# A decoder kernel on one core: the first 64 row maxima of masked attention are moved from the start of their own stage into the stage before it

## The chip, the cores and the metric

The kernel runs as one program on one core of one Trainium2 chip. The metric is the device time of one execution in microseconds (us); the median of a few runs is given. Inside a core five engines work side by side, each through its own list of instructions in order: TensorE (PE; its weight loads are shown apart as PEld), VectorE (DVE), ScalarE (ACT), GpSimd (POOL) and SyncE (SP), which here issues nearly all DMA transfers. They wait for one another by semaphores alone.

## The reference, cut to what matters

The reference is a decoder of two layers on `x` of shape (4, 512, 256). Each of its six blocks ends as `x = layernorm(x + block(x))`. The blocks are dilated attention, a two-way attention with a context, a mixture of eight experts, a decaying recurrence, masked attention and a gated feed-forward. The change lies between the fourth and the fifth. The fifth is:

```
Q = split_heads(q @ W_q + b_q)          # q is x, 16 heads of 16
K = split_heads(k @ W_k + b_k)          # k and v are the context
V = split_heads(v @ W_v + b_v)
scores = einsum('bhqd,bhkd->bhqk', Q, K) / sqrt(16)
scores = where(mask == 0, -1e9, scores)
attn = softmax(scores, axis=-1)
out = einsum('bhqk,bhkd->bhqd', attn, V) ... @ W_o + b_o
```

The softmax needs the maximum of every row of scores ahead of the exponentials. For one batch these are 4 tiles of 128 queries times 16 heads, 64 units; a unit is the 128x512 scores of one tile and head.

## The kernel before

The program goes through stages, one after another, each closed by a barrier of all engines (`Stage`, line 34). Two of them matter here.

**The settling stage** (`settle_and_project`, line 1970). It sums the expert outputs of each of the four batches (`take`), normalises them (the "N" norms), runs the recurrence (`rotate` on POOL, `recur` on DVE, `sums` on PE, `add` on DVE), normalises again (the "R" norms) and projects: keys K0 to K3 from the context, queries Q0 to Q3 from the normalised `x`. Each projection (`project` on PE) is split into a high and a low f16 part (`high` on ACT, `low` on DVE), and SP stores both in HBM (`store`). PE turns each normalised batch by transposes (`turn_x`). The order of all this is written out by hand, engine by engine: on PE `sums(2)`, `turn_x("N3")`, `project("K3")`, `project("Q1")`, `turn_x("R2")`, `sums(3)`, `project("Q2")`, `turn_x("R3")`, `project("Q3")` end the stage; on DVE `recur(2)`, `low("K3")`, `add(2)`, `low("Q1")`, `recur(3)`, `add(3)`, `low("Q2")`, `low("Q3")`. The accumulators are eight PSUM banks in four pairs; the pair `bias_bank` is written for the last time by `biases(3)` and read for the last time in `take(3)`.

**The stacks.** For the masked scores each batch needs its queries and keys in another layout, read back from HBM into SBUF by eight transfers of 256 KB (`Stacks.load`, line 214). There are two such pairs of buffers. Pair 0 is there from the settling stage on, and SP fills it with batch 0 behind the stores of K3. Pair 1 is only allocated for the masked stage.

**The masked stage** (`masked_attention`, line 2302). At its start SP loads weights, biases, the context of batch 0, the edges and stacks of pair 1 and the context of batch 1. PE and DVE go through the 64 maxima of batch 0: PE makes a unit's scores in one of three banks (line 2387), DVE adds the mask and takes the row maximum (line 2511). Then PE turns the maxima (line 2393), ACT copies them, SP sends them as one more row into stack 0 (`row`, line 2353), PE and DVE make the values (lines 2404 and 2517), and four turns follow, one a batch. A turn has 16 steps of four scores (lines 2415 and 2416 on PE, the exponential on ACT at line 2487), and from its third step on, n = 2, it mixes in the 64 maxima of the next batch. So at n = 2 PE waits for the next batch's stacks (`stacks.wait_loaded`). In turn 0 these are pair 1, asked for at the start of the stage; in turns 1 and 2 they are asked for when the turn before has made its last score.

Of the kernel before, what the change touches and what calls it, by code (L numbers as in the profile page):

```python
# [14 lines left out]
P = 128  # L15
# [1951 lines left out]
TURNED = ("N0", "N1", "R0", "N2", "R1", "N3", "R2", "R3")  # L1967
PROJECTED = ("K0", "K1", "K2", "Q0", "K3", "Q1", "Q2", "Q3")

def settle_and_project(nc, k, w, m, y_slots, stacks, masks, ready_dram, halves, q_dram, k_dram):  # L1970

# [3 lines left out]
    with Stage(nc) as ctx:  # L1975
# [37 lines left out]
        @block.sync  # L2013
        def _(sp):
            def load_ctx(i):
                sp.dma_start(cb[:, i % 2, :, :], w["ctxT"][:, :, batch_cols(i)]).then_inc(ctx_loaded[i % 2].sem, 16)

            def store(name):
                n, i = PROJECTED.index(name), int(name[1])
                dst = q_dram if name[0] == "Q" else k_dram  # L2020
                for j in range(KD):
                    rows = slice(j * P, (j + 1) * P)
                    sp.wait_ge(hi_ready.sem, hi_ready.at(n, j + 1))
                    sp.dma_start(dst[0, rows, batch_cols(i)], hi[:, n % 2, j, :]).then_inc(stored[n % 2].sem, 16)
# [12 lines left out]
            stacks.set_edges(sp, k["edges"], 0)  # L2037
            store("K0")
            load_ctx(2)
            store("K1")  # L2040
            load_ctx(3)
            store("K2")
            store("Q0")
            store("K3")
            sp.wait_ge(stored[0].sem, stored[0].at(0, 16 * 2 * KD))
            sp.wait_ge(stored[1].sem, stored[1].at(1, 16 * 2 * KD))
            stacks.load(sp, 0, 0)
            for name in ("Q1", "Q2", "Q3"):
# [41 lines left out]
        def _(pe):  # L2090
# [86 lines left out]
        @block.scalar
        def _(act):
# [42 lines left out]
        def _(dve):  # L2221
# [68 lines left out]
            low("Q0")  # L2290
            take(3)
            recur(2)
            low("K3")
            add(2)
            low("Q1")
            recur(3)
            add(3)
            low("Q2")
            low("Q3")

def masked_attention(nc, k, w, stacks, mask_q, mask_k, halves):


    with Stage(nc) as ctx:
        def sb(name, shape, dt=F32):
            return ctx.enter_context(nc.sbuf_tensor(f"c_{name}", shape, dt))

        wv, wo, bv, bo = sb("wv", [P, KD, D]), sb("wo", [P, KD, D]), sb("bv", [P, D]), sb("bo", [P, D])
        mine_loaded = ctx.semaphore("c_mine_loaded")
        cb = sb("cb", [P, 2, KD, SEQ])  # L2310
        ve = sb("ve", [P, TILES, H, 2 * DH])
        mx = sb("mx", [P, TILES, H], F16)
        masked = sb("masked", [P, 2, SEQ])
# [13 lines left out]
        INVERT = {TILES * (g + 1) + 1: g for g in range(QUADS - 1)}  # L2327
        TURN_BACK = max(INVERT) - 1
        v_banks = (banks[1], banks[0])
        loaded = [Signal(ctx, nc, f"c_loaded{n}", 16) for n in range(2)]  # L2330
        v_done = Signal(ctx, nc, "c_v_done", TILES)
        v_kept = Signal(ctx, nc, "c_v_kept", TILES)
        s_done = Signal(ctx, nc, "c_s_done", NA)
        s_max = Signal(ctx, nc, "c_s_max", NA)
        m_turned = Signal(ctx, nc, "c_m_turned", 1)
        m_kept = Signal(ctx, nc, "c_m_kept", 1)
        m_row = [Signal(ctx, nc, f"c_m_row{n}", 16) for n in range(2)]
# [7 lines left out]

        @block.sync
        def _(sp):
            def load(i, half):
                sp.dma_start(cb[:, half, :, :], w["ctxT"][:, :, batch_cols(i)]).then_inc(loaded[half].sem, 16)

            def row(i, half):
                sp.wait_ge(m_kept.sem, m_kept.at(i, 1))
                sp.dma_start(stacks.q[half][MAX_ROW:ROWS, :, :], mt[:, :]).then_inc(m_row[half].sem, 16)

            for tensor, name in ((wv, "xw_v"), (bv, "xb_v"), (wo, "xw_o"), (bo, "xb_o")):
                sp.dma_start(tensor[(slice(None),) * len(tensor.shape)], w[name]).then_inc(mine_loaded, 16)
            load(0, 0)
            stacks.set_edges(sp, k["edges"], 1)
            stacks.load(sp, 1, 1)
            load(1, 1)  # L2360
            row(0, 0)
            sp.dma_start(halves["wh"][:, :], halves["high_dram"][:, 0:FFN_EARLY]).then_inc(early_loaded, 16)
            sp.dma_start(halves["scale"][:, :, :], w["ffn_scale"]).then_inc(early_loaded, 16)
            with sp.Fori(0, B // 2 - 1) as two:
                for half in range(2):
                    row(two * 2 + (half + 1), 1 - half)
                    sp.wait_ge(t_done.sem, t_done.at(two * 2 + half, NS))
                    stacks.load(sp, two * 2 + (half + 2), half)
# [12 lines left out]
        def _(pe):
# [79 lines left out]
                    values(i + 1, 1 - half)  # L2461
                tail.tensor_out(pe, i)

            stacks.wait_edges(pe, 0)
            stacks.wait_loaded(pe, 0, 0)
            for u in range(NA):
                maximum(0, 0, u)
            turn_maxima(0)
            stacks.wait_edges(pe, 1)
            pe.wait_ge(mine_loaded, 64)  # L2470
            values(0, 0)
            all_batches(pe, turn)
            norm.tensor(pe, B - 1, (u_bank, misc))

# [28 lines left out]

        @block.vector
        def _(dve):
            def maximum(i, u, first=False):
                t, h = u // H, u % H
                if u >= 2 or not first:
                    wait_first(dve, s_max.sem, s_max.at(i, u - 1), k["passed"])
                wait_first(dve, s_done.sem, s_done.at(i, u + 1), k["passed"])  # L2510
                dve.tensor_tensor_reduce(masked[:, u % 2, :], banks[u % MAX_BANKS][:, :], mask_q[:, t, :], 1.0, MASKED, ALU.add, ALU.max,  # L2511
                                         mx[:, t, h:h + 1]).then_inc(s_max.sem, 1)
# [206 lines left out]
def decoder(nc, w, out):  # L2719

    with Stage(nc) as ctx:
# [42 lines left out]
        def from_mixture_on(m, y_slots):  # L2764
            with ExitStack() as late:
                with Stage(nc) as cross:
                    stacks = Stacks(cross, nc, "c", q_dram, k_dram, 2)
                    stacks.allocate(cross, nc)
                    masks = cross.enter_context(nc.sbuf_tensor("c_masks", [P, 2, TILES, SEQ], F16))
                    settle_and_project(nc, k, w, m, y_slots, stacks, masks, ready_dram, halves, q_dram, k_dram)  # L2770
# [3 lines left out]
                    masked_attention(nc, k, w, stacks, masks[:, 0, :, :], masks[:, 1, :, :], halves)  # L2774
# [70 lines left out]
```

## Time and profile before

| | us |
|---|---|
| median of 3 runs (lowest to highest) | 1700.71 (1699.34 to 1703.17) |
| the profiled execution, its own time | 1694.84 |
| its span, first to last instruction | 1693.1 |
| first maximum's matmul of the masked stage, after the start of the span | 989.31 |
| first score of n = 2 in turn 0 | 1040.54 |

PE is busy 84% of the span, DVE 53%, ACT 33%. These shares are means over stages with different limits. Times in the rows are microseconds from the start of the span. A row of a timeline gives start, length, engine, line, operation, out<-in, shapes and count, and in brackets how long the engine had idled before and what ended that. The column PEclk is TensorE's granted clock as a share of 2.4 GHz: 1.00 is 2.4 GHz, 0.50 is 1.2 GHz.

### The profile page before, as it was taken

The numbers are of one execution on the slowest core, as the hardware profiler recorded it, in microseconds if no ns is written. First come the engines' busy times: TensorE is split into PE (matmuls) and PEld (weight loads), VectorE is DVE, ScalarE is ACT, GpSimd is POOL, SyncE is SP. The second block draws the span as 40 slices with busy tenths as digits, with TensorE's granted clock in tenths as the row PEclk, the third lists the DMA queues.
The fourth block names the chain that finished last, engine by engine and source line by source line (L and its number), as shares of the span: only waits on it lengthen the run. The fifth ranks groups of instructions, "written<-read, shape, count | busy, mean of one in ns | idle before, by whom it ended". The sixth has DMA issues, their size and how long they took to land. (4 is left out here: it accounts for less than half of the span.)

```text
span 1693.1 us, 25439 instructions
## 1 busy us (share of the span) xinstructions
PE 1422.8 (84%) x8870; PEld 834.9 (49%) x8899; DVE 904.2 (53%) x2069; ACT 552.0 (33%) x975; POOL 254.2 (15%) x240
## 2 busy tenths in 40 slices
PE   7679999499991899999544679989899689999997
PEld 4346565256651789898333413333333235353544
DVE  3544452255557666665577566747472153635453
ACT  1023336123333333333213204536465422212221
POOL 1020000000002356550562100000000000101000
PEclk9879989799995899999767857979799899999999
DMA  6985210343304355540430671050500130000000
GB/s 157 192 189 78 69 45 2 113 155 100 99 25 174 90 178 186 186 141 27 142 96 25 78 116 76 1 63 1 63 1 1 40 164 0 13 0 12 0 12 12
DMA packets 75727, 132.24 MB, mean 78 GB/s; under 512 B 8627, under 2 KB 54444, under 8 KB 74476
## 3 DMA queue, kind: packets, MB, share of 16 engines
q1 hardware_dynamic: 65500, 114.58, 26.7%
q0 software_dynamic: 3744, 10.23, 2.3%
q10 hardware_dynamic: 6384, 6.10, 1.0%
q8 instruction: 63, 1.03, 0.3%
q14 instruction: 36, 0.29, 0.1%
HBM read 94.85 MB, written 35.65 MB: 77 GB/s over the span
## 5 line engine op out<-in xcount | busy, mean ns | idle before, releaser
L2511 DVE CUSTOM_DVE_ANT_0 c_masked<-c_bank,c_masks 128x512 f32<-128x512 f32 x256 | 165.6, 688 | 74.7 <-PE c_bank L2387 74.0
L2487 ACT ACTIVATE c_probs<-c_score 128x512 f32<-128x512 f32 x256 | 145.5, 602 | 109.2 <-PE c_score L2416 102.5
L1699 PE MATMUL e_h<-e_xh,m_w 128*128 128x256 f16 x736 | 127.2, 276 | 1.4 <-DVE e_xl L1798 1.4
L1711 PE MATMUL e_y<-m_w,xT 128*128 x1104 | 124.1, 273 | 0.8 <-issue 0.8
L2704 DVE CAST f_high<-f_hf 128x512 bf16<-128x512 f32 x96 | 44.4, 463 | 144.7 <-ACT f_hf L2685 143.7
L2387 PE MATMUL c_bank<-c_ks,c_qs 65*128 65x512 f16 x256 | 112.8, 446 | 8.1 <-PEq L48 5.9
L801 DVE TENSOR_REDUCE a_mx<-a_max 128x4 f16<-128x512 f32 (+2 forms) x192 | 79.3, 463 | 71.6 <-PE a_max L587 70.8
L1711 PEld LDWEIGHTS e_y<-m_w,xT 128*128 128x128 f16 x1104 | 107.8, 98 | 13.8 <-issue 1.3
L2415 PE MATMUL c_score<-c_masks,ident 128*128 128x512 f16 x256 | 100.8, 394 | 10.9 <-DMA c_ks<-k_parts 10.3
L775 ACT ACTIVATE a_probs<-a_score 128x512 f32<-128x512 f32 x112 | 67.1, 599 | 123.5 <-PE a_score L620 123.5
L1699 PE MATMUL e_h<-e_xl,m_w 128*128 128x256 f16 x368 | 101.7, 276 | 0.0
L2685 ACT ACTIVATE f_hf<-f_bank,f_scale 128x512 f32<-128x512 f32 x64 | 44.0, 687 | 174.1 <-PE f_bank L2626 174.1
L2416 PE MATMUL c_score<-c_qs,c_ks 66*128 66x512 f16 x256 | 100.3, 392 | 0.0
L2626 PE MATMUL f_bank<-f_high,f_wh 128*128 128x512 bf16 x248 | 94.0, 379 | 5.6 <-DVE f_low L2706 5.6
L2626 PE MATMUL f_bank<-f_low,f_wh_late 128*128 128x512 bf16 x256 | 97.0, 379 | 0.6
L2626 PE MATMUL f_bank<-f_low,f_wh 128*128 128x512 bf16 x256 | 97.0, 379 | 0.4
L1754 ACT ACTIVATE e_hf<-e_h,e_b_in 128x256 f32<-128x256 f32 x184 | 77.3, 471 | 55.7 <-PE e_h L1699 55.2
L2626 PE MATMUL f_bank<-f_high,f_wh_late 128*128 128x512 bf16 x244 | 92.5, 379 | 0.0
L1699 PEld LDWEIGHTS e_h<-e_xh,m_w 128*128 x736 | 73.0, 99 | 10.8 <-issue 1.8
L2427 PE MATMUL c_u<-c_probs,c_ve 128*32 128x512 f32 x512 | 72.4, 640 | 2.7 <-ACT xT L162 2.7
L2706 DVE TENSOR_TENSOR f_low<-f_hf,f_high 128x512 bf16<-128x512 f32 x96 | 68.8, 717 | 3.3
L1811 DVE TENSOR_TENSOR xT<-e_hf,xT 128x512 f16<-128x512 f32 x92 | 66.3, 721 | 3.2
(373 smaller groups left out, 2556.1 us busy)
## 6 DMA issues: line engine op xcount, KB each, us to landing
e_raw<-in_ffn_w SPq DMA_DIRECT2D x32, 352.0 KB, 4.0
m_w<-in_moe_w SPq DMA_DIRECT2D x20, 512.0 KB, 4.1
y_slots<-e_y ACTq DMA_DIRECT2D x23, 256.0 KB
ffn_high<-e_raw_high SPq DMA_DIRECT2D x32, 176.0 KB, 2.5
ffn_low<-e_raw_low SPq DMA_DIRECT2D x32, 176.0 KB, 3.8
f_wl<-ffn_low SPq DMA_DIRECT2D x1, 5632.0 KB
a_qs<-q_parts SPq DMA_DIRECT2D x16, 256.0 KB, 11.2
a_ks<-k_parts SPq DMA_DIRECT2D x16, 256.0 KB, 12.6
```

The costliest lines, as they stand in the source:

```text
L801: last = dve.tensor_reduce(mx[:, max_slot(j, h), h:4 * g + 4:step], s[:, first::step, :], AX.X, ALU.max)
L1699: last = pe.matmul(hb[g][:, n, :], weights(ws, base + (c * HID + hc * P), P), xs[:, half, c, :], start=first, stop=(ws == 1 and c == KD - 1))
L1711: last = pe.matmul(yb[half][:, s * D:(s + 1) * D], hs[:, half, hc, s * P:(s + 1) * P], weights(ws, base + (W_IN + hc * D), D), start=(hc = ...
L1754: last = act.activation(hf[:, hc, :], hb[g][:, n, :], ACT.Gelu, bias=b_in[:, bass.ds(e_at + hc, 1)])
L2387: pe.matmul(banks[u % MAX_BANKS][:, :], stacks.q[half][0:MAX_ROW, h, t * P:(t + 1) * P], stacks.kk[half][0:MAX_ROW, h, :], start=True, sto ...
L2415: pe.matmul(out, k["ident16"][:, :], mask_k[:, kt, :], start=True, stop=False)
L2416: last = pe.matmul(out, stacks.kk[half][0:ROWS, h, kt * P:(kt + 1) * P], stacks.q[half][0:ROWS, h, :], start=False, stop=True)
L2427: last = pe.matmul(u_bank[32 * m:32 * m + 32, :], ve[:, kt, 4 * g + m, :], probs[:, kt % 2, m, :], start=(kt == 0), stop=(kt == TILES - 1) ...
L2487: act.activation(probs[:, n % 2, h, :], score[p % SCORE_BANKS][:, :], ACT.Exp).then_inc(exp_done.sem, 1)
L2511: dve.tensor_tensor_reduce(masked[:, u % 2, :], banks[u % MAX_BANKS][:, :], mask_q[:, t, :], 1.0, MASKED, ALU.add, ALU.max, mx[:, t, h:h + ...
L2626: last = pe.matmul(out, stationary, moving, start=first and n == 0, stop=last_one and n == len(pairs) - 1)
L2706: dve.tensor_tensor(low[dst][:, hc, :], hf[:, hc % 2, :], high[dst][:, hc, :], ALU.subtract).then_inc(low_ready.sem, 1)
```

## The change

The 64 maxima of batch 0, the loads of the masked stage's weights and biases and of the contexts of batches 0 and 1 move into the settling stage, into a class of their own. The maxima use the two banks of `bias_bank` instead of three. SP loads stack 0 ahead of K3's stores. The masked stage begins with the turning of the maxima; on SP the row of maxima now stands ahead of the edges and stacks of pair 1.

```diff
+class FirstMaxima:
+    BANKS = 2
...
+    def tensor(self, pe, stacks, banks, units):
+        for u in units:
+            t, h = u // H, u % H
+            if u >= self.BANKS:
+                pe.wait_ge(self.s_max.sem, self.s_max.at(0, u - self.BANKS + 1))
+            pe.matmul(banks[u % self.BANKS][:, :], stacks.q[0][0:MAX_ROW, h, t * P:(t + 1) * P],
+                      stacks.kk[0][0:MAX_ROW, h, :], start=True, stop=True).then_inc(self.s_done.sem, 1)
...
@@ settle_and_project, SP
-            store("K3")
             sp.wait_ge(stored[0].sem, stored[0].at(0, 16 * 2 * KD))
             sp.wait_ge(stored[1].sem, stored[1].at(1, 16 * 2 * KD))
             stacks.load(sp, 0, 0)
+            store("K3")
+            early.sync(sp, w)
             for name in ("Q1", "Q2", "Q3"):
                 store(name)
...
@@ settle_and_project, PE
             sums(2)
+            pe.wait_ge(settled.summed.sem, settled.summed.at(B - 1, TILES))
+            stacks.wait_edges(pe, 0)
+            stacks.wait_loaded(pe, 0, 0)
+            early.tensor(pe, stacks, bias_bank, range(0, 5))
             turn_x("N3", settled)
+            early.tensor(pe, stacks, bias_bank, range(5, 13))
             project("K3")
...
@@ settle_and_project, DVE
             recur(2)
+            dve.wait_ge(masks_loaded, 16)
+            early.vector(dve, bias_bank, masks[:, 0, :, :], range(0, 13))
             low("K3")
             add(2)
             low("Q1")
             recur(3)
+            early.vector(dve, bias_bank, masks[:, 0, :, :], range(13, 15))
             add(3)
             low("Q2")
+            early.vector(dve, bias_bank, masks[:, 0, :, :], range(15, 25))
             low("Q3")
+            early.vector(dve, bias_bank, masks[:, 0, :, :], range(25, TILES * H))
...
@@ masked_attention, SP
-            for tensor, name in ((wv, "xw_v"), (bv, "xb_v"), (wo, "xw_o"), (bo, "xb_o")):
-                sp.dma_start(tensor[(slice(None),) * len(tensor.shape)], w[name]).then_inc(mine_loaded, 16)
-            load(0, 0)
+            row(0, 0)
             stacks.set_edges(sp, k["edges"], 1)
             stacks.load(sp, 1, 1)
-            load(1, 1)
-            row(0, 0)
...
@@ masked_attention, PE
-            stacks.wait_edges(pe, 0)
-            stacks.wait_loaded(pe, 0, 0)
-            for u in range(NA):
-                maximum(0, 0, u)
             turn_maxima(0)
+            values(0, 0)
             stacks.wait_edges(pe, 1)
-            pe.wait_ge(mine_loaded, 64)
-            values(0, 0)
             all_batches(pe, turn)
```

PE, from the end of `sums(2)` on, before (`n_turn_bank` is `turn_x`, `n_proj` is `project`):

```order
L2125 MATMUL n_sum_bank<-ident,r_wave_c 128x128
L2114 MATMUL n_turn_bank<-ident,x 128x128 x8
L2141 MATMUL n_proj<-n_cb,n_wk 128x512 x4
L2141 MATMUL n_proj<-xT,n_wq 128x512 x4
L2114 MATMUL n_turn_bank<-ident,x 128x128 x8
L2125 MATMUL n_sum_bank<-ident,n_turning 128x128 x2
```

The same place on PE now (`n_bias_bank<-c_ks,c_qs` are the moved maxima):

```order
L2173 MATMUL n_sum_bank<-ident,r_wave_c 128x128
L362 MATMUL n_bias_bank<-c_ks,c_qs 128x512 x5
L2162 MATMUL n_turn_bank<-ident,x 128x128 x8
L362 MATMUL n_bias_bank<-c_ks,c_qs 128x512 x8
L2189 MATMUL n_proj<-n_cb,n_wk 128x512 x4
L2189 MATMUL n_proj<-xT,n_wq 128x512 x4
L2162 MATMUL n_turn_bank<-ident,x 128x128 x8
L362 MATMUL n_bias_bank<-c_ks,c_qs 128x512 x2
```

Thirteen maxima stand ahead of the projection of K3, five of them ahead of the transposes of N3.

PE at the end of the settling stage and the start of the masked one, now (the branches are the stage's border):

```order
L2189 MATMUL n_proj<-xT,n_wq 128x512 x4
L362 MATMUL n_bias_bank<-c_ks,c_qs 128x512 x4
L2162 MATMUL n_turn_bank<-ident,x 128x128 x8
L362 MATMUL n_bias_bank<-c_ks,c_qs 128x512 x6
L2189 MATMUL n_proj<-xT,n_wq 128x512 x4
L362 MATMUL n_bias_bank<-c_ks,c_qs 128x512 x39
L45 UNCONDITIONAL_BRANCH
L2429 UNCONDITIONAL_BRANCH
L2442 MATMUL c_bank<-ident,c_mx 16x128 x4
L2453 MATMUL c_bank<-c_wv,c_cb 128x256 x8
```

Ten maxima stand around the transposes of R3, ahead of Q3, and 39 behind Q3, still in the settling stage.

SP at the start of the masked stage, now (`c_qs<-c_mt` is the row of maxima, then edges and stacks of pair 1):

```order
L2407 DMA c_qs<-c_mt 1x16x512
L209 DMA c_ks<-edges 2x16x512
L209 DMA c_qs<-edges 1x16x512
L221 DMA c_qs<-q_parts 16x16x512
L221 DMA c_ks<-k_parts 16x16x512
```

The stacks of pair 1 stay the first eight big loads of the masked stage; the row of maxima has moved ahead of them.

## Rows read from the trace of the kernel before

**Rows 1.** Groups by line, 989 to 1030 us, DVE: busy us, mean ns | idle before.

```profile
L2511 DVE CUSTOM_DVE_ANT_0 c_masked<-c_bank,c_masks 128x512 f32<-128x512 f32 x64 | 39.2, 684 | 0.0
```

**Rows 2.** Timeline of PE, 895 to 1045 us.

```profile
941.01 1.04 PE L2114 MATMUL n_turn_bank<-ident,x 128*128 128x128 f32 x8
941.89 3.60 PE L2141 MATMUL n_proj<-n_cb,n_wk 128*128 128x512 f32 x8
...
975.16 1.94 PE L2114 MATMUL n_turn_bank<-ident,x 128*128 128x128 f32 x8 [3.56 <-ACT x L377]
977.78 5.59 PE L2141 MATMUL n_proj<-xT,n_wq 128*128 128x512 f32 x8 [0.68 <-ACT xT L2184]
989.31 1.44 PE L2387 MATMUL c_bank<-c_ks,c_qs 65*128 65x512 f16 x3 [5.94 <-PEq L48]
...
1029.59 0.59 PE L2393 MATMUL c_bank<-ident,c_mx 128*16 128x128 f16 x4 [1.22 <-DVE c_mx L2511]
...
1040.54 0.39 PE L2415 MATMUL c_score<-c_masks,ident 128*128 128x512 f16 x1
```

**Rows 3.** Timeline of DVE in the settling stage, 895 to 1045 us.

```profile
944.59 0.75 DVE L2270 SCALAR_TENSOR_TENSOR n_lo<-n_proj,n_bias,n_hi 128x512 f16<-128x512 f32 x1 [10.61 <-ACT n_hi L2196]
...
981.60 0.75 DVE L2263 SCALAR_TENSOR_TENSOR n_q_full<-n_proj,n_bias,n_q_scale 128x512 f32<-128x512 f32 x1 [7.83 <-PE n_proj L2141]
...
984.08 1.46 DVE L2268 TENSOR_TENSOR n_lo<-n_q_full,n_hi 128x512 f16<-128x512 f32 x2
```

**Rows 4.** Timeline of SP's DMA queue, 895 to 1045 us: when a transfer is issued.

```profile
919.84 0.45 SPq L2026 DMA_DIRECT2D q_parts<-n_lo  x1
...
992.01 0.72 SPq L209 DMA_DIRECT2D c_ks<-edges  x1
...
993.39 1.09 SPq L221 DMA_DIRECT2D c_qs<-q_parts  x1
...
1030.82 0.55 SPq L2353 DMA_DIRECT2D c_qs<-c_mt  x1
```

**Rows 5.** DMA issues, 905 to 1045 us: count, KB each, us to landing.

```profile
f_wh<-ffn_high SPq DMA_DIRECT2D x1, 3072.0 KB, 9.8
...
q_parts<-n_lo SPq DMA_DIRECT2D x8, 128.0 KB, 2.0
```

**Rows 6.** Timelines of SP, PE and DVE in turns 1 and 2.

```profile
1100.68 0.59 SPq L221 DMA_DIRECT2D c_qs<-q_parts  x1
...
1122.59 0.61 PE L2415 MATMUL c_score<-c_masks,ident 128*128 128x512 f16 x1 [4.84 <-DMA c_ks<-k_parts]
1122.99 0.63 PE L2416 MATMUL c_score<-c_qs,c_ks 66*128 66x512 f16 x1
1123.42 0.63 PE L2387 MATMUL c_bank<-c_ks,c_qs 65*128 65x512 f16 x1
1124.24 0.69 DVE L2511 CUSTOM_DVE_ANT_0 c_masked<-c_bank,c_masks 128x512 f32<-128x512 f32 x1 [10.54 <-PE c_bank L2387]
...
1187.15 0.59 SPq L221 DMA_DIRECT2D c_qs<-q_parts  x1
...
1209.67 0.61 PE L2415 MATMUL c_score<-c_masks,ident 128*128 128x512 f16 x1 [5.47 <-DMA c_ks<-k_parts]
```

**Rows 7.** Timeline of ACT, exponentials of turns 0 and 1.

```profile
1041.18 2.56 ACT L2487 ACTIVATE c_probs<-c_score 128x512 f32<-128x512 f32 x4 [0.77 <-PE c_score L2416]
...
1048.62 2.56 ACT L2487 ACTIVATE c_probs<-c_score 128x512 f32<-128x512 f32 x4 [1.16 <-PE c_score L2416]
...
1123.66 0.60 ACT L2487 ACTIVATE c_probs<-c_score 128x512 f32<-128x512 f32 x1 [7.90 <-PE c_score L2416]
...
1135.07 2.56 ACT L2487 ACTIVATE c_probs<-c_score 128x512 f32<-128x512 f32 x4 [1.16 <-PE c_score L2416]
```

**Rows 8.** Busy time by stretch: us, PE, PEld, DVE, ACT, POOL, PEclk, DMA share, GB/s.

```profile
974.90:981.50 6.60, 5.66 (x13) 3.23 (x14) 0.00 (x0) 1.29 (x3) 0.00 (x0) 0.50 0.05 17
...
990.00:1029.00 39.00, 37.81 (x63) 6.32 (x61) 38.95 (x129) 0.00 (x0) 2.35 (x1) 0.50 0.70 103
```

More of the change, by code:

```diff
@@ L328, in share, with __init__, sb, load @@
     return list(range(total * n // steps, total * (n + 1) // steps))
+class FirstMaxima:
+    BANKS = 2
+    def __init__(self, ctx, nc):
+        def sb(name, shape, dt=F32):
+            return ctx.enter_context(nc.sbuf_tensor(f"c_{name}", shape, dt))
+        self.wv, self.wo, self.bv, self.bo = sb("wv", [P, KD, D]), sb("wo", [P, KD, D]), sb("bv", [P, D]), sb("bo", [P, D])
+        self.cb = sb("cb", [P, 2, KD, SEQ])
+        self.mx = sb("mx", [P, TILES, H], F16)
+        self.masked = sb("masked", [P, 2, SEQ])
+        self.mine_loaded = ctx.semaphore("c_mine_loaded")
+        self.loaded = [Signal(ctx, nc, f"c_loaded{n}", 16) for n in range(2)]
+        self.s_done = Signal(ctx, nc, "c_s_done", TILES * H)
+        self.s_max = Signal(ctx, nc, "c_s_max", TILES * H)
+    def load(self, sp, w, i, half):
+        sp.dma_start(self.cb[:, half, :, :], w["ctxT"][:, :, batch_cols(i)]).then_inc(self.loaded[half].sem, 16)
+    def sync(self, sp, w):
+        for tensor, name in ((self.wv, "xw_v"), (self.bv, "xb_v"), (self.wo, "xw_o"), (self.bo, "xb_o")):
+            sp.dma_start(tensor[(slice(None),) * len(tensor.shape)], w[name]).then_inc(self.mine_loaded, 16)
+        for half in range(2):
+            self.load(sp, w, half, half)
+    def tensor(self, pe, stacks, banks, units):
[5 more added lines that the diff above has]
+                      stacks.kk[0][0:MAX_ROW, h, :], start=True, stop=True).then_inc(self.s_done.sem, 1)
+    def vector(self, dve, banks, mask_q, units):
+        for u in units:
+            t, h = u // H, u % H
+            if u >= 2:
+                dve.wait_ge(self.s_max.sem, self.s_max.at(0, u - 1))
+            dve.wait_ge(self.s_done.sem, self.s_done.at(0, u + 1))
+            dve.tensor_tensor_reduce(self.masked[:, u % 2, :], banks[u % self.BANKS][:, :], mask_q[:, t, :], 1.0, MASKED, ALU.add, ALU.max,
+                                     self.mx[:, t, h:h + 1]).then_inc(self.s_max.sem, 1)
 class Settled:
@@ L1968, with settle_and_project @@
 PROJECTED = ("K0", "K1", "K2", "Q0", "K3", "Q1", "Q2", "Q3")
-def settle_and_project(nc, k, w, m, y_slots, stacks, masks, ready_dram, halves, q_dram, k_dram):
+def settle_and_project(nc, k, w, m, y_slots, stacks, masks, early, ready_dram, halves, q_dram, k_dram):
     with Stage(nc) as ctx:
@@ L2047, in _ @@
             stacks.load(sp, 0, 0)
+            store("K3")
+            early.sync(sp, w)
             for name in ("Q1", "Q2", "Q3"):
                 store(name)
+            sp.wait_ge(early.mine_loaded, 64)
+            for half in range(2):
+                sp.wait_ge(early.loaded[half].sem, early.loaded[half].at(0, 16))
             sp.wait_ge(masks_loaded, 16)
@@ L2171, in _ @@
             turn_x("R2", recurred)
+            early.tensor(pe, stacks, bias_bank, range(13, 15))
             sums(3)
             project("Q2")
+            early.tensor(pe, stacks, bias_bank, range(15, 19))
             turn_x("R3", recurred)
+            early.tensor(pe, stacks, bias_bank, range(19, 25))
             project("Q3")
+            early.tensor(pe, stacks, bias_bank, range(25, TILES * H))
         @block.scalar
@@ L2296, in _, with masked_attention @@
             recur(3)
+            early.vector(dve, bias_bank, masks[:, 0, :, :], range(13, 15))
             add(3)
             low("Q2")
+            early.vector(dve, bias_bank, masks[:, 0, :, :], range(15, 25))
             low("Q3")
-def masked_attention(nc, k, w, stacks, mask_q, mask_k, halves):
+            early.vector(dve, bias_bank, masks[:, 0, :, :], range(25, TILES * H))
+def masked_attention(nc, k, w, stacks, early, mask_q, mask_k, halves):
     with Stage(nc) as ctx:
@@ L2306, in sb @@
             return ctx.enter_context(nc.sbuf_tensor(f"c_{name}", shape, dt))
-        wv, wo, bv, bo = sb("wv", [P, KD, D]), sb("wo", [P, KD, D]), sb("bv", [P, D]), sb("bo", [P, D])
-        mine_loaded = ctx.semaphore("c_mine_loaded")
-        cb = sb("cb", [P, 2, KD, SEQ])
+        wv, wo, bv, bo = early.wv, early.wo, early.bv, early.bo
+        cb, mx, masked = early.cb, early.mx, early.masked
+        loaded, s_done, s_max = early.loaded, early.s_done, early.s_max
         ve = sb("ve", [P, TILES, H, 2 * DH])
-        mx = sb("mx", [P, TILES, H], F16)
-        masked = sb("masked", [P, 2, SEQ])
         mt = sb("mt", [H, SEQ], F16)
@@ L2329, in masked_attention @@
         v_banks = (banks[1], banks[0])
-        loaded = [Signal(ctx, nc, f"c_loaded{n}", 16) for n in range(2)]
         v_done = Signal(ctx, nc, "c_v_done", TILES)
         v_kept = Signal(ctx, nc, "c_v_kept", TILES)
-        s_done = Signal(ctx, nc, "c_s_done", NA)
-        s_max = Signal(ctx, nc, "c_s_max", NA)
         m_turned = Signal(ctx, nc, "c_m_turned", 1)
@@ L2347, in _ @@
         def _(sp):
-            def load(i, half):
-                sp.dma_start(cb[:, half, :, :], w["ctxT"][:, :, batch_cols(i)]).then_inc(loaded[half].sem, 16)
             def row(i, half):
@@ L2368, in _ @@
                     stacks.load(sp, two * 2 + (half + 2), half)
-                    load(two * 2 + (half + 2), half)
+                    early.load(sp, w, two * 2 + (half + 2), half)
             row(B - 1, 1)
@@ L2374, in _ @@
         def _(pool):
-            pool.wait_ge(mine_loaded, 64)
             with pool.Fori(0, B) as i:
@@ L2505, in _, with maximum @@
         def _(dve):
-            def maximum(i, u, first=False):
+            def maximum(i, u):
                 t, h = u // H, u % H
-                if u >= 2 or not first:
-                    wait_first(dve, s_max.sem, s_max.at(i, u - 1), k["passed"])
+                wait_first(dve, s_max.sem, s_max.at(i, u - 1), k["passed"])
                 wait_first(dve, s_done.sem, s_done.at(i, u + 1), k["passed"])
@@ L2537, in _ @@
             chain.base, chain.per = chain.n, Norm.CHAIN
-            for u in range(NA):
-                maximum(0, u, first=True)
-            dve.wait_ge(mine_loaded, 64)
             values(0)
@@ L2769, in from_mixture_on @@
                     masks = cross.enter_context(nc.sbuf_tensor("c_masks", [P, 2, TILES, SEQ], F16))
-                    settle_and_project(nc, k, w, m, y_slots, stacks, masks, ready_dram, halves, q_dram, k_dram)
+                    early = FirstMaxima(cross, nc)
+                    settle_and_project(nc, k, w, m, y_slots, stacks, masks, early, ready_dram, halves, q_dram, k_dram)
                     for name, shape, dt in (("wh", [P, FFN_EARLY], BF16), ("scale", [P, 4, HC], F32)):
@@ L2773, in from_mixture_on @@
                     stacks.allocate(cross, nc)
-                    masked_attention(nc, k, w, stacks, masks[:, 0, :, :], masks[:, 1, :, :], halves)
+                    masked_attention(nc, k, w, stacks, early, masks[:, 0, :, :], masks[:, 1, :, :], halves)
                 feed_forward(nc, k, w, halves, out)
```

## The prediction, made before the changed kernel ran

> **What bounds the kernel now.** I read the groups by line first, then the timelines of PE, DVE and SP around the border of the two stages, then the same view of turns 1 and 2, which already do what turn 0 is about to do.
>
> At the start of the masked stage DVE is the bound: 64 maxima take 39.2 us without a gap, 0.61 us each [rows 1], from 989.31 to the turning at 1029.59 [rows 2]. It looks like a piece of serial work that could go elsewhere. But under these 39 us SP asks for the stacks of pair 1 (first load at 993.39 [rows 4]), so that PE does not wait at n = 2 of turn 0: 1040.54 follows 10.95 us after the turning [rows 2]. In turns 1 and 2 nothing covers that load, and PE stands there until it lands: 21.9 us after the first issue in turn 1 (1100.68 to 1122.59), 22.5 in turn 2 (1187.15 to 1209.67) [rows 6]. So the price of the cover can be read.
>
> In the settling stage DVE has large gaps: 10.61 us before K3's low part, 7.83 before Q3 [rows 3]. They are waits for a chain that runs through PE: sums, transposes, projection, ACT, DVE. What stands ahead of a projection on PE is late for that chain.
>
> **The change part by part.** Each term is a shift against the kernel before, in us, from its one profiled execution (span 1693.1, own time 1694.84; the median of the runs is 5.9 higher, and I add the sum to the median).
>
> *Stack 0, loaded earlier.* The last store of Q0 is issued at 919.84 [rows 4] and takes 2.0 to land [rows 5]; the load is asked for at about 921.8 and, at 21.9 to 22.5, ready at 943.7 to 944.3. PE has ended sums(2) and would start N3 at 941.01 [rows 2]. It waits about 3 us. I take 944.0.
>
> *Thirteen maxima ahead of K3.* With two banks PE may write a unit only when the unit two before it has been read. At the slow clock, 1.2 GHz, a score's start to ACT's read takes 0.67 (1122.99 to 1123.66 [rows 6, 7]) and to DVE's 0.82 (1123.42 to 1124.24 [rows 6]), and DVE's reading 0.69; a pair of units then takes 1.36 to 1.51, a unit 0.68 to 0.755. At the full clock I put the way to DVE at half of this, and DVE bounds a unit by 0.61 [rows 1]. PE leaves the thirteen when eleven are read: 6.7 to 8.3. Ahead of these comes the first score's way, 0.4 to 0.8, behind them the last one's issue, about 0.4, and of N3's transposes (1.04, or 1.94 as at 975.16 [rows 2]) what DVE does not cover with the unit in hand, 0.4 to 1.3. So K3 starts 7.5 to 10.8 after the stack, at 951.2 to 955.1 instead of 941.89 [rows 2]: 9.3 to 13.2 late. I take 11.6, nearer to the slow clock, since PE has just idled. DVE's own order says the same: its thirteen maxima stand ahead of low(K3), and the stack comes at the moment, 944.59, at which its gap ends.
>
> *K3 on a PE that has idled.* Eight matmuls take 3.60 at full clock and 5.59 in Q3, which starts slow [rows 2, 8]: 0 to 2.0, taken at 1.5. What follows (low(K3), add(2), low(Q1), recur(3), sums(3), add(3)) hangs on this link by link, so all is 13.1 late. Maxima 13 and 14 stand while sums(3) runs and cost nothing; if sums(3) were quicker they would cost 1.2.
>
> *Ten maxima around R3.* Those ahead of its transposes end as R3's normalisation does: 0 to 0.3. Six stand between R3 and Q3; PE leaves them after four reads, 2.4 to 3.0, and a first way of 0.7, less the 0.68 that it waits there anyway [rows 2]. Taken at 3.0. With the lateness so far, low(Q3) ends **16.1** late (12.3 to 18.5).
>
> *39 maxima behind Q3.* Nothing else is left then: 39 by 0.61 is 23.9, by 0.755 29.4. In the old stage the stream of maxima ran for 39 us at a clock of 0.50 [rows 8], although PE's records fill 37.81 us of it. I take **28**: full clock at first from Q3, then slow.
>
> *The stage's foot.* From the end of low(Q3) (984.08 + 1.46 = 985.54 [rows 3]) to the first maximum are 3.77, in which Q3's last store lands (2.0 [rows 5]). The store is now covered, the barrier stays: **-2.1** (-2.8 to -1.4). The weights and contexts, which move behind K3's stores, have 30 us to land and cost nothing; if they were late, PE would wait for them at the stage's end.
>
> *The masked stage up to n = 2.* Before, 51.23 (989.31 to 1040.54). Now the row of maxima is issued 1.23 after the turning starts (1029.59 to 1030.82), its issue takes 0.6, the two edges 1.38 (992.01 to 993.39) [rows 2, 4]: the first load of pair 1 is asked for at 3.2 and lets PE go at 25.1 to 25.7. The values and steps 0 and 1 need 10.95 of this; PE stands for over 14 us. **-25.8**. This is the step against the change: it takes the cover off a transfer that is not moved itself.
>
> *After that stall.* In turn 1, from n = 2 to n = 4, ACT's exponentials need 11.41 (1123.66 to 1135.07), in turn 0 without a stall 7.44 (1041.18 to 1048.62) [rows 7]: **+4.0** (0 if the clock held, which it did not there).
>
> Sum: 16.1 + 28 - 2.1 - 25.8 + 4.0 = **+20.2**, so 1715.0 against the execution's 1694.84, and 1720.9 against the median of 1700.71. The ends of all terms give +7 to +25; with the stall's clock as measured, +11 to +25.
>
> **The rivals.**
>
> *The cover holds, no change.* The 25 early maxima need 15.3 and the two large gaps hold 18.4 [rows 3]. If they fitted in, low(Q3) would not be late, the rest would run at 0.61 and the sum be 0 + 23.9 - 2.1 - 25.8 + 4.0 = 0.0: 1700.7. It decides once lateness and tail together stay under 27. Against it: the first gap ends when the stack arrives. 6%.
>
> *The stacks load quickly, faster.* If the eight loads went at the rate of the feed-forward's weights (3072 KB in 9.8 [rows 5]), 2048 KB would take 6.5: no wait before the maxima, no stall at n = 2 (3.2 + 6.5 is under 10.95, so -40.3), no slow clock behind it. With a lateness of 12.5: 12.5 + 28 - 2.1 - 40.3 = -1.9, and -6.0 with a quick tail: 1694.7 to 1698.8. For it speaks only that the queue holds nothing else then. Against it stand both loads of rows 6. 4%. The Trainium skill (DMA: Bandwidth & Descriptors, Specifications) puts the line rate at pieces of 512 bytes and more, and a stack's pieces are 1 KB; by that this case would be the rule, and the trace disagrees with 21.9 us.
>
> *The tail keeps the full clock.* PE goes from Q3 into the maxima without idling, and 0.50 after R3's start follows an idle of 3.56 us [rows 2, 8]; the old stream had started slow. Then the tail is 23.9 and the sum 16.1: 1716.8, slower all the same. Against it: thin work never lifted the clock in 39 us, and may not hold it. 20%. The Trainium skill (TensorE: Matmul & The Clock Gate, What's actually happening) has the array fall back after idling, which the tail never does; by that rule 1716.8 is the time, and no row here shows a thin stream that starts fast.
>
> **How the numbers follow.** Forecast as summed 70%, full-clock tail 20%, no change 6%, quick loads 4%. A difference under 0.2% (3.4 us) is about what runs of this kernel cannot tell. Slower 0.90, within 0.06, faster 0.04 (the quick loads lie at its edge, and I count them all here). The range goes from the low ends with the stall's clock as measured, +8 to +11, taken at +8.3, to the high ends and the spread of the runs, +27: 1709 to 1728. Predicted: 1721.
>
> **What would show it.** In the changed profile: stack 0 landing near 944 and PE waiting for it before N3; K3's projection near 953; the first score's projection of Q3 near 994; 39 maxima in a row at 0.7 each, PEclk mostly 0.50; the masked stage starting near 1031; PE idle for some 14 us at n = 2, released by DMA; turn 1 as long as before. Wrong: K3 before 946 (the maxima are covered), an idle below 5 us at n = 2 (pair 1 comes sooner), or a tail at 0.61.

## The result and the profile after

| | us | ratio to before (95% interval) |
|---|---|---|
| changed kernel, 4 runs beside 4 of before | 1726.2 (1720.58 to 1730.74), before 1700.55 | 1.0161 (1.0139 to 1.0183) |
| changed kernel again, 6 runs beside 17 of before | 1719.39 (1714.97 to 1731.98), before 1699.35 | 1.0145 (1.011 to 1.018) |

The change makes the kernel some 20 to 26 us slower by the medians, 25 to 27 by the ratios (a ratio is not the quotient of the two medians; here the two differ by up to 0.003). The forecast was 1721, in 1709 to 1728.

The first profiled execution of the changed kernel is 30 us longer than that of before (1725.06 against 1694.84), but 8 us of this are none of the change's. PE's timeline at the start of `sums(2)`, ahead of every changed instruction, of before, of the changed kernel, and of its second profiled execution:

```profile
934.03 1.22 PE L2125 MATMUL n_sum_bank<-ident,n_turning 128*128 128x128 f32 x4 [11.11 <-DVE n_turning L2248]
```

```profile
942.25 1.22 PE L2173 MATMUL n_sum_bank<-ident,n_turning 128*128 128x128 f32 x4 [11.12 <-DVE n_turning L2305]
```

```profile
933.66 1.22 PE L2173 MATMUL n_sum_bank<-ident,n_turning 128*128 128x128 f32 x4 [11.11 <-DVE n_turning L2305]
```

The first execution of the changed kernel is 8.2 us late there and the second 0.4 early, so this is a difference between executions. I read the second, whose own time is 1716.34, and add 0.37 to its rows to set them against before. Its PE timeline, at the places of [rows 2]:

```profile
943.63 0.61 PE L362 MATMUL n_bias_bank<-c_ks,c_qs 65*128 65x512 f16 x2 [2.65 <-DMA c_ks<-k_parts]
...
946.85 1.91 PE L2162 MATMUL n_turn_bank<-ident,x 128*128 128x128 f32 x8
...
953.12 1.22 PE L362 MATMUL n_bias_bank<-c_ks,c_qs 65*128 65x512 f16 x2 [0.29 <-DVE c_mx L371]
954.13 5.39 PE L2189 MATMUL n_proj<-n_cb,n_wk 128*128 128x512 f32 x8
...
989.29 1.92 PE L2162 MATMUL n_turn_bank<-ident,x 128*128 128x128 f32 x8
...
995.07 5.40 PE L2189 MATMUL n_proj<-xT,n_wq 128*128 128x512 f32 x8
...
1003.30 0.39 PE L362 MATMUL n_bias_bank<-c_ks,c_qs 65*128 65x512 f16 x1 [2.40 <-DVE c_mx L371]
1003.91 0.39 PE L362 MATMUL n_bias_bank<-c_ks,c_qs 65*128 65x512 f16 x1 [0.22 <-DVE c_mx L371]
1004.60 0.39 PE L362 MATMUL n_bias_bank<-c_ks,c_qs 65*128 65x512 f16 x1 [0.30 <-DVE c_mx L371]
1005.21 0.39 PE L362 MATMUL n_bias_bank<-c_ks,c_qs 65*128 65x512 f16 x1 [0.22 <-DVE c_mx L371]
1005.90 1.22 PE L362 MATMUL n_bias_bank<-c_ks,c_qs 65*128 65x512 f16 x2 [0.29 <-DVE c_mx L371]
1007.41 1.22 PE L362 MATMUL n_bias_bank<-c_ks,c_qs 65*128 65x512 f16 x2 [0.30 <-DVE c_mx L371]
...
1032.94 0.58 PE L2442 MATMUL c_bank<-ident,c_mx 128*16 128x128 f16 x4 [2.22 <-PEq L48]
...
1058.65 0.61 PE L2464 MATMUL c_score<-c_masks,ident 128*128 128x512 f16 x1 [14.67 <-DMA c_ks<-k_parts]
```

Its DVE timeline: the end of the settling rounds (low(Q3)), as in [rows 3], and the first maximum of the tail:

```profile
1001.17 1.46 DVE L2325 TENSOR_TENSOR n_lo<-n_q_full,n_hi 128x512 f16<-128x512 f32 x2
1002.55 0.68 DVE L371 CUSTOM_DVE_ANT_0 c_masked<-n_bias_bank,c_masks 128x512 f32<-128x512 f32 x1
```

Its SP and ACT timelines at the start of the masked stage, as in [rows 4, 7] (the row of maxima and pair 1's first load; the first exponentials of steps 2 and 4):

```profile
1034.16 0.60 SPq L2407 DMA_DIRECT2D c_qs<-c_mt  x1
...
1036.18 1.06 SPq L221 DMA_DIRECT2D c_qs<-q_parts  x1
```

```profile
1059.72 0.60 ACT L2531 ACTIVATE c_probs<-c_score 128x512 f32<-128x512 f32 x1 [15.93 <-PE c_score L2465]
...
1070.68 1.91 ACT L2531 ACTIVATE c_probs<-c_score 128x512 f32<-128x512 f32 x3 [1.16 <-PE c_score L2465]
```

And its windows: the tail of 39 maxima, the stage's foot, PE's stand ahead of step 2 (columns as in [rows 8]):

```profile
1002.63:1031.56 28.93, 21.60 (x37) 3.78 (x37) 25.55 (x79) 0.00 (x0) 0.00 (x0) 0.55 0.04 14
1031.56:1032.94 1.38, 0.00 (x1) 0.03 (x2) 0.01 (x1) 0.00 (x0) 0.00 (x0) 0.50 0.00 0
...
1044.00:1058.80 14.80, 0.15 (x1) 0.13 (x2) 0.00 (x0) 0.00 (x0) 0.00 (x0) 0.58 1.16 135
```

This is where the old stage's 39 us of maxima went. Against before, K3 starts 12.6 late, R3 14.5 and Q3 17.7; low(Q3) ends 17.5 late; 28.9 us of maxima follow it; and the masked stage, now without maxima, still needs 25.7 us to step 2, since PE waits 14.67 for pair 1.

### The profile page after: what moved, and what is told of

The parts are those of the page before. It is cut to its first block and busy times, and to the rows that moved or that the text cites. A ratio compares the mean times of both kernels' runs of the same rounds, so it can differ in the third digit from the quotient of the medians.

```text
span 1723.0 us, 25376 instructions
## 1 busy us (share of the span) xinstructions
PE 1432.6 (83%) x8870; PEld 842.3 (49%) x8899; DVE 907.6 (53%) x2069; ACT 551.9 (32%) x975; POOL 254.3 (15%) x240
## 5 line engine op out<-in xcount | busy, mean ns | idle before, releaser
L2554 DVE CUSTOM_DVE_ANT_0 c_masked<-c_bank,c_masks 128x512 f32<-128x512 f32 x192 | 126.6, 690 | 91.8 <-PE c_bank L2436 91.5
L1755 PEld LDWEIGHTS e_y<-m_w,xT 128*128 128x128 f16 x1104 | 107.8, 98 | 13.2 <-issue 0.7
L1743 PEld LDWEIGHTS e_h<-e_xh,m_w 128*128 x736 | 72.9, 99 | 10.8 <-issue 1.9
L2436 PE MATMUL c_bank<-c_ks,c_qs 65*128 65x512 f16 x192 | 75.2, 397 | 1.6 <-DVE c_mx L2554 1.6
L2464 PEld LDWEIGHTS c_score<-c_masks,ident 128*128 128x128 f16 x256 | 25.6, 100 | 97.2 <-ACT c_probs L2531 39.0
```

Source lines behind the costliest of these rows:

```text
L1743: last = pe.matmul(hb[g][:, n, :], weights(ws, base + (c * HID + hc * P), P), xs[:, half, c, :], start=first, stop=(ws == 1 and c == KD - 1))
L1755: last = pe.matmul(yb[half][:, s * D:(s + 1) * D], hs[:, half, hc, s * P:(s + 1) * P], weights(ws, base + (W_IN + hc * D), D), start=(hc = ...
L2436: pe.matmul(banks[u % MAX_BANKS][:, :], stacks.q[half][0:MAX_ROW, h, t * P:(t + 1) * P], stacks.kk[half][0:MAX_ROW, h, :], start=True, sto ...
L2464: pe.matmul(out, k["ident16"][:, :], mask_k[:, kt, :], start=True, stop=False)
```

## The experiments

Medians come from different chips, so each ratio is to the runs of before beside it. To compare small steps I use spans within the traces: A, from the start of `sums(2)` to the end of low(Q3); B, from there to the end of the last maximum; C, from the start of `sums(2)` to the first exponential of step 4. Behind step 4 the traces of the changed kernel and of the first seven experiments are alike: 643.9 to 645.7 us to the end, 644.5 in before.

| kernel | A | B | C | ratio (interval) |
|---|---|---|---|---|
| before | 51.5 | 44.0 | 114.6 | 1 |
| changed, again | 69.0 | 28.9 | 137.0 | 1.0145 (1.011 to 1.018) |
| 1 loads only | 51.9 | 43.9 | 114.9 | 1.0004 (0.9984 to 1.0024) |
| 2 none ahead of K3 | 55.2 | 38.6 | 133.2 | 1.0103 (1.008 to 1.0127) |
| 3 the wait alone | 58.9 | 38.7 | 136.9 | 1.0145 (1.0118 to 1.0173) |
| 4 pair 1 in the tail | 69.0 | 28.9 | 118.3 | 1.0010 (0.999 to 1.0031) |
| 5 four banks | 68.7 | 23.8 | 135.0 | 1.0109 (1.0085 to 1.0133) |
| 6 2, 4 and 5 together | 55.2 | 31.8 | 107.8 | 0.9942 (0.9921 to 0.9963) |
| 7 as 6, 58 in the tail | 52.0 | 35.4 | 108.0 | 0.9940 (0.9915 to 0.9964) |

**The changed kernel again.**

> The changed kernel as it is, once more, beside the kernel before on the same chip. Its first trace lost 22.2 us between the start of sums(2) and the masked stage's fourth step, and stood 8.2 us later already at the start of sums(2), a place ahead of every changed instruction. Theory (the 8.2 us are a difference of two executions in the first 142 us, as in the other traces, where sums(2) begins anywhere from 934 to 942): 20 to 23 us over the kernel before, a ratio of 1.012 to 1.0135, and sums(2) anywhere between 934 and 942. Rival (the change makes the early stages later too, by its memory or its code): sums(2) at 941 to 943 again and 27 to 30 us over.

C is 137.0, 22.4 more than before, and `sums(2)` began at 933.66: the execution explains the 8 us, the change does not. Over all traces `sums(2)` began anywhere from 931.6 to 942.3.

**1. Loads only.** In the settling stage all `early.tensor` and `early.vector` calls and the wait for stack 0 are dropped; the masked stage has its 64 maxima in three banks again, with the row of maxima behind the loads of pair 1.

> The kernel before with only the loads moved: batch 0's stacks ahead of K3's stores, the weights and contexts behind them in the settling stage; all 64 maxima stay in the masked stage, in its three banks. Theory (the loss comes from the maxima in PE's and DVE's row and from pair 1's stacks, whose load has lost its cover; the moved loads cost nothing themselves): 1700.5 us, within 3; from the start of sums(2) to the end of low(Q3) 51.5 us as before, and 39 us of maxima that still hide pair 1's stacks. Rival (the moved transfers disturb the stores of K3 and the Qs, and by them the settling stage): that stretch 54 us or more, time 1703 to 1712.

1699.13 beside 1698.35: no difference clear of the interval, and A as before. The moved loads cost nothing that can be seen; the loss comes with the maxima.

**2. No maxima ahead of K3.**

```diff
             sums(2)
-            (wait for stack 0)
-            early.tensor(pe, stacks, bias_bank, range(0, 5))
             turn_x("N3", settled)
-            early.tensor(pe, stacks, bias_bank, range(5, 13))
             project("K3")
...
             turn_x("R2", recurred)
+            (wait for stack 0)
...
```

The wait, three lines of the kernel, now stands ahead of the first two units. They come ahead of `sums(3)`, ten more around R3, and 52 stay for the tail.

> The changed kernel with the first 13 maxima no longer ahead of K3: units 0 and 1 stand where 13 and 14 stood, 2 to 5 ahead of R3, 6 to 11 ahead of Q3, and 52 behind Q3. Theory (units ahead of K3 push K3, Q1 and all behind them, one for one, the wait for the stack included): K3 back by 12.5 and its slow start by 1.7, so 14.3 us off the settling rounds, and 13 more units of 0.73 in the tail, 9.4 us: 4.8 less than the changed kernel, 1721.4 us (1719 to 1724). Rival (they lie in time in which both engines idle anyway, and the lateness comes from the rounds of R2 and R3): the tail grows by 9.4 and nothing is given back, 1735.

A falls by 13.8, B grows by 9.7, C falls by 3.8 where 4.8 was expected (1717.82 beside 1698.35). K3 is back at its old length:

```profile
945.74 1.04 PE L2162 MATMUL n_turn_bank<-ident,x 128*128 128x128 f32 x8
946.61 3.60 PE L2189 MATMUL n_proj<-n_cb,n_wk 128*128 128x512 f32 x8
```

**3. The wait alone.** Kernel 2, with PE's wait for stack 0 put back ahead of `turn_x("N3", settled)`.

> The kernel with no maxima ahead of K3 (13 fewer than the changed one there), but PE still waits for batch 0's stacks ahead of turning N3, as in the changed kernel. Theory (what stands behind the waiting instruction on PE is late one for one): N3 starts 9.9 us after sums(2) instead of 7.2, K3 and all behind it 2.7 later, low(Q3) ends 57.9 us after sums(2) starts instead of 55.2: 2.7 us over the kernel without the wait, some 1720.5 us. Rival (the rounds of R2 and R3 have slack for it): 55.2 us again, 1717.8.

A grows by 3.7, more than the 2.7 expected (1721.03 beside 1699.35). The rest goes with the clock: after standing 2.51 us PE makes K3 in 5.01 instead of 3.60.

```profile
941.45 1.39 PE L2162 MATMUL n_turn_bank<-ident,x 128*128 128x128 f32 x8 [2.51 <-issue]
942.63 5.01 PE L2189 MATMUL n_proj<-n_cb,n_wk 128*128 128x512 f32 x8
```

With this the 13 maxima have a price of their own: ahead of K3 they cost 69.0 - 58.9 = 10.1 us, behind Q3 38.7 - 28.9 = 9.8. So the "gaps" in front of K3 cover nothing, and what kernel 2 wins is the wait and the slow clock behind it.

**4. Pair 1 loaded under the tail.** The stacks lie where the gathered rows lay, and SP asks for them behind Q3's stores:

```diff
                 store(name)
+            stacks.set_edges(sp, k["edges"], 1)
+            sp.wait_ge(stored[1].sem, stored[1].at(2, 16 * 2 * KD))
+            stacks.load(sp, 1, 1)
...
             row(0, 0)
-            stacks.set_edges(sp, k["edges"], 1)
-            stacks.load(sp, 1, 1)
...
```

> The changed kernel with pair 1's stacks loaded in the settling stage, behind Q3's stores, so under the tail of maxima; to have room, they lie where the gathered rows lay, and the settling stage shares the context buffers. Theory (the changed kernel loses in its masked stage the cover of that load): the 14.8 us in which PE idles ahead of step 2 go, and with them the slow clock behind it (step 2 to 4 of the exponentials 7.4 us instead of 10.9): 18.3 less, 1708 us (1706 to 1711). Rival (another wait stands right behind this one, or the load slows the tail): step 2 still starts over 15 us after the row of the maxima is issued, 1713 to 1726.

C falls by 18.7 to 118.3 (1701.68 beside 1698.35): the stall and its slow clock alone are most of the loss. ACT's timeline, steps 0 and 1 together, then 2 and 4 (7.44 apart):

```profile
1046.10 4.03 ACT L2532 ACTIVATE c_probs<-c_score 128x512 f32<-128x512 f32 x8 [4.31 <-PE c_score L2466]
1050.89 2.56 ACT L2532 ACTIVATE c_probs<-c_score 128x512 f32<-128x512 f32 x4 [0.77 <-PE c_score L2466]
...
1058.33 2.56 ACT L2532 ACTIVATE c_probs<-c_score 128x512 f32<-128x512 f32 x4 [1.16 <-PE c_score L2466]
```

**5. Four banks in the tail.** `bias_bank + sum_bank` in place of `bias_bank` for units 25 to 63.

> The changed kernel with its last 39 maxima going round in four banks, those of the biases and of the sums, instead of two. Theory (with two banks PE and DVE wait for each other, 1.51 us for two units; with more, DVE's own 0.61 us a unit as in the masked stage before): 39 x (0.73 - 0.61) = 4.5 us less, 1721.7 us (1719.5 to 1723.5). Rival (DVE's chain through its two masked buffers sets the pace): 0.73 a unit as now, 1726.

The mechanism holds: B is 23.8, 0.61 a unit, 5.1 less. In the trace the gain does not: C falls by 2.0 only (1719.57 beside 1698.35). Pair 1 is asked for 5.1 us earlier too, PE stands nearly as long (13.98), and behind it the clock stays at 1.2 GHz for all of steps 2 and 3, 14.20 us instead of 10.96. Windows of this kernel and of the changed one, from the first exponential of step 2 to that of step 4:

```profile
1062.75:1076.95 14.20, 14.20 (x41) 3.69 (x40) 5.62 (x16) 4.78 (x9) 0.00 (x0) 0.50 0.34 141
```

```profile
1059.72:1070.68 10.96, 10.96 (x41) 3.10 (x40) 5.47 (x16) 4.78 (x8) 0.00 (x0) 0.67 0.46 191
```

Why the clock came back later there stays open. This is one execution, the longest of the kernel's six, and the times do not tell a gain of 2 us from one of 5: the ratio is 1.0109 (1.0085 to 1.0133), against 1.0145 (1.011 to 1.018) for the changed kernel.

**6. All three.** Kernels 2, 4 and 5 in one.

> The changed kernel with all three edits: no maxima ahead of K3 (6 ahead of R3 and 6 ahead of Q3 remain, 52 behind Q3), four banks for the 52, pair 1's stacks loaded under them. Theory (the three costs are separate and add up): from the start of sums(2) 55.2 us to the end of low(Q3), 52 x 0.61 = 31.8 of maxima, 13.0 to step 2 and 7.4 to step 4: 107.4 against 114.6 before, so 7 us faster than the kernel before, ratio 0.996. Rival (the tail now ends before pair 1 is loaded, or the clock stays low behind it, so that the gain of the banks is given back): step 2 to 4 takes 11 us or more or PE idles ahead of step 2, ratio 0.998 to 1.001.

1691.26 beside 1699.35, faster than before. C is 107.8 (expected 107.4): the three costs are separate, and without a stall the gain of the banks stays. The windows of the tail and of steps 2 and 3: DVE is busy throughout at 0.61 a unit, although PEclk is 0.55; behind it the clock is full.

```profile
993.92:1025.69 31.77, 28.30 (x48) 4.97 (x48) 31.77 (x105) 0.00 (x0) 0.00 (x0) 0.55 0.72 80
1039.05:1046.49 7.44, 7.44 (x41) 2.50 (x40) 5.33 (x16) 4.78 (x9) 0.00 (x0) 1.00 0.01 2
```

**7. 58 in the tail.** Kernel 6 with its six maxima ahead of Q3 moved behind it.

> As the kernel with all three edits, but the six maxima ahead of Q3 moved behind it too: 6 units in the settling rounds, 58 in four banks behind Q3. Theory (ahead of Q3 a unit costs half a us and its slow start, behind Q3 0.61: no matter): 51.8 us to the end of low(Q3), 58 x 0.61 = 35.5 of maxima, sum within 1 us of the kernel with all three, ratio 0.996. Rival (units ahead of Q3 are free, since PE and DVE idle there): 3.7 us slower than that kernel.

1687.56 beside 1699.35, C within 0.3 of kernel 6. The six that remain ahead of `sums(3)` and R3 cost 0.5 us of A together: these are the only ones that a gap hides. The six ahead of Q3 had cost 3.2 in kernel 6.

**8. Two queues for pair 1.** The changed kernel, with `stacks.load(sp, 1, 1, (0, 2))` on SP and `stacks.load(act, 1, 1, (1, 3))` on ACT.

> The changed kernel, with pair 1's eight stack loads given out by two queues at once: the parts that go to partitions 0 to 15 and 32 to 47 by SP, those to 16 to 31 and 48 to 63 by ACT, right behind its copy of the maxima. In the changed kernel PE waits 22.5 us for these 2 MB, at 102 GB/s, while the feed-forward's weights, to 128 partitions, move at 449 GB/s in the same stretch. Theory (a load is slow since each of its transfers writes only 16 partitions, and they go one behind the other): two at a time into different partitions take about half, 11 to 12.5 us; PE stands 3 to 5 us instead of 14.7 ahead of step 2, and the time is 10 us less, 1709 us, 14 less if the clock holds. Rival (the pieces of 1 KB cost the transfer engines their time wherever they go; all 16 are busy then): 22 us as now, 1719.5 us. The Trainium skill (SBUF: State Buffer, Door 1: The DMA port swizzle) has the rate go by how many of 16 ports the partitions reach, four partitions to a slot; by it 16 partitions reach 4 of them, an estimate of 109 GB/s, and the two queues would reach 8.

1722.27 beside 1700.37, ratio 1.0139 (1.0108 to 1.0169): the faster load did not come. ACT asked first at 1040.28, PE went on at 1063.13, 22.9 later:

```profile
1063.13 0.43 PE L2464 MATMUL c_score<-c_masks,ident 128*128 128x512 f16 x1 [4.81 <-DMA c_ks<-k_parts]
```

The stand ahead of step 2 is shorter only because SP's edges came late behind ACT's loads and PE had already waited 5.76 for them. The row of GB/s in 40 slices of 1038 to 1060 us, over both queues:

```profile
GB/s 0 0 0 15 0 0 32 274 145 104 104 115 115 99 106 102 112 101 97 104 121 153 102 104 108 151 104 102 106 149 108 99 108 101 102 101 101 102 102 182
```

Most slices stand near 102, as with one queue. But the two queues hardly carried at the same time. From 1043 to 1046 us ACT's had 107.5% of the 16 engines' time and SP's 8.4%; from 1053 to 1056 SP's had 104.4% and ACT's 10.8%. So this kernel does not show what two loads side by side would do. The Trainium skill (SBUF — State Buffer, Door 1: The DMA port swizzle) has 16 partitions reach 4 of the 16 ports, with about 109 GB/s for these. The 102 of a queue by itself is near this.

**9 and 10. Two queues in turns 0 and 1.** Kernel 7, where PE still stands 5.37 us in turn 1 and 5.29 in turn 2; now POOL asks for parts 1 and 3 of batches 2 and 3, and SP for parts 0 and 2. Kernel 7's row:

```profile
1115.12 0.61 PE L2462 MATMUL c_score<-c_masks,ident 128*128 128x512 f16 x1 [5.37 <-DMA c_ks<-k_parts]
```

> The kernel with 58 maxima in four banks behind Q3 and pair 1 under them, and now also the stacks of batches 2 and 3 given out by two queues, SP and POOL, in turns 0 and 1 of the masked stage, where PE waits 5.4 us for them ahead of step 2. Theory (as above): both waits go, and with them the slow clock behind each (4 us): 10 to 18 us less than that kernel, 1670 to 1678 us against 1687.6. Rival: the load takes 22 us as now, no change.

1674.94 beside 1700.37, ratio 0.9858 (0.9833 to 0.9884), the fastest kernel here, with no wait ahead of step 2 in either turn. But in kernel 8 two queues had won nothing, and here too they carried one behind the other: POOL's alone from 1094 to 1100 us, SP's alone from 1103 on. What differs is the start. POOL had asked when the turn's last score was made, SP 6.5 us later, behind its row of maxima:

```profile
1091.76 0.69 POOL L221 DMA_DIRECT2D c_qs<-q_parts  x1 [62.42 <-PE c_score L2467]
```

```profile
1097.64 0.54 SPq L2408 DMA_DIRECT2D c_pair<-c_mt  x1
1098.22 0.59 SPq L221 DMA_DIRECT2D c_qs<-q_parts  x1
```

So kernel 10 has POOL wait for that row too (`pool.wait_ge(m_kept.sem, m_kept.at(i + 1, 1))`).

> As the kernel whose stacks of batches 2 and 3 go by SP and POOL, but POOL asks for its half only when SP can, behind the row of the next maxima. The load by SP and ACT showed that two queues move the 2 MB no faster together (22 us, 102 GB/s), and still that kernel was some 13 us faster than the one with SP alone: POOL had asked at 1091.76, SP at 1098.22. Theory (the gain is the 6.5 us earlier start, which SP cannot have since the row stands ahead of the load in its queue): the wait ahead of step 2 is back with about 5 us in each of two turns, and the slow clock behind it, 1684 to 1690 us. Rival (POOL's queue, which cuts larger pieces, moves its half faster): still 1675.

1689.17 beside 1698.7, ratio 0.9951 (0.9928 to 0.9974): most of the gain is gone, and PE stands again, 2.25 us in turn 1, where 5 was expected, and 3.18 in turn 2.

```profile
1111.50 0.61 PE L2467 MATMUL c_score<-c_masks,ident 128*128 128x512 f16 x1 [2.25 <-DMA c_ks<-k_parts]
```

From the first exponential of step 4 in turn 0 to the end the traces have 645.5 us in kernel 7, 642.0 in kernel 10 and 631.9 in kernel 9. So of 13.6 us the earlier start gives 10.1, and the two queues by themselves 3.5, which the times cannot tell from nothing (0.9951 against kernel 7's 0.9940). That part is a faster load, against what kernel 8 had suggested. From the first issue to PE's start are 19.6 us (1091.86 to 1111.50) instead of 22.4 in kernel 7 (1092.69 to 1115.12). From 1100 to 1106 us, while both queues carried (POOL's 64 and 58% of the engines' time in the two halves, SP's 47 and 50%), the rate was 134 and 135 GB/s.

## Why the prediction was right, and where its terms were off

| term | predicted | measured (second execution) |
|---|---|---|
| stack 0 ready | 944.0 | 943.63 + 0.37 = 944.0 |
| K3 starts late | 11.6 (9.3 to 13.2) | 954.50 - 941.89 = 12.6 |
| K3's slow start | 1.5 | 5.39 - 3.60 = 1.8 |
| round of R3 | 3.0 | 17.7 - 14.5 = 3.2 |
| low(Q3) late | 16.1 (12.3 to 18.5) | 17.5 |
| tail of 39 | 28 | 28.9 |
| foot | -2.1 | 1.38 - 3.77 = -2.4 |
| masked stage to n = 2 | -25.8 | 25.71 - 51.23 = -25.5 |
| slow clock behind the stall | +4.0 | 10.96 - 7.44 = +3.5 |
| sum | +20.2 | +22.0 |

The mechanisms behind the sum held. Two terms were sized too small, lateness by 1.4 and tail by 0.9, mostly for one reason. A unit in two banks was put at 0.68 to 0.755 and taken towards the middle. Measured, a pair takes 1.51 at almost every place, the slow end: only the tail's first few go at full clock (records of 0.39). K3's slow start, 0.3 above its term, was put down to PE's idling; kernel 3, with the wait and no maxima, has 1.4 of the 1.8. The other terms missed by 0.5 or less, partly against each other, so some of the closeness of the sum is luck. Two low ends are not added up rightly: 0.4, 6.7, 0.4 and 0.4 are 7.9 and not 7.5 ahead of K3, and the range starts from +8.3, while the low ends gave +7, or +11 with the stall's clock. Neither moves the forecast.

"The cover holds" fell: lateness and tail together are 46.4, not under 27, and by kernels 2 and 3 the gaps ahead of K3 hid none of the thirteen. "The stacks load quickly" fell on 22.5 us from first issue to PE's start (1036.18 to 1058.65). By the line rate that the Trainium skill (DMA: Bandwidth & Descriptors, Specifications) gives pieces of 512 bytes and more, 1694.7 to 1698.8 was the time, and the trace disagrees with it again.

"The tail keeps the full clock" fell too: the clock held for a few units (PEclk 0.93 from 1002.63 to 1006 us), then stood at 0.50 to 1031, 0.55 over the tail. Here a reading of the prediction was wrong as well. It had the tail begin without idling, but after its first two units PE stands 2.40 us, while DVE is still at low(Q3). Behind this the idles are 0.2 to 0.3. In kernel 3 a stand of 2.51 us, with no maxima behind it, was followed by a slow K3. So whether this stand or the thin stream behind it brought the clock down is not shown; that the stream did not bring it back is. The Trainium skill (TensorE: Matmul & The Clock Gate, What's actually happening) has the array fall back after idling. The trace agrees so far as the fall comes behind that stand, and the 1716.8 that the prediction gave for this rule rested on a tail without one.

The time in the first set of runs lies 5 above the forecast, 2 of which are the sum's; in the second it lies 1.6 below. Both are within the spread of the executions, 10 and 17 us, so the second is no finer a hit than the first. The other 3 us of the first are not explained.

## What to carry to other kernels

Before serial work is moved away from the start of a stage, look at what its time covers. Here 39 us of maxima hid a 22 us load, and that cover was worth 18.7 us of the loss; once the load moved along with the work, the change was even (kernel 4), and with enough banks and no wait at the head of PE's queue it won 0.6% (kernels 6 and 7). An engine's gap is room only if the chain does not run through it: thirteen units in front of K3 cost as much as behind everything. And an early request can be worth more than a fast one: asking for half a load 6.5 us earlier removed waits of 5.3 to 5.4 us, which two queues starting together only shortened to 2.3 and 3.2.

## What the runs showed of the hardware that was not expected

Loads of the stacks (256 KB each to 16 partitions, in pieces of 1 KB) move at about 102 GB/s from one queue, and from SP's and ACT's in kernel 8, while all 16 DMA engines count as busy (share 1.16 over the 14.80 us of PE's stand, whose 135 GB/s take in the start of the weights that follow). The feed-forward's weights, to 128 partitions, reach 449 GB/s in the changed kernel's first execution. What limits the stacks was not found, but two readings bear on it. In kernel 9 POOL's queue alone moved packets of about 4 KB at 107 and 100 GB/s (1094 to 1100 us), so larger packets did not help. In kernel 10, with POOL's and SP's queues at work in different partitions at the same time, the rate was 134 and 135.

A stand of about 14 us ahead of the same work was followed by 1.2 GHz for all of the 14.2 us of steps 2 and 3 in one kernel, and by a granted clock of 0.67 over 10.96 us in another.
